# A wait on SyncE between the load of x and all other loads of a six-block decoder kernel

## The chip, the cores and the metric

The kernel runs on all 8 cores of one Trainium2 chip, with the batch split over the cores: each core handles two sequences of 64 tokens, 128 tokens in all, and exchanges nothing with the others. The metric is the device time in microseconds of the slowest core.

## The reference

Six blocks, each added to the running x (16 sequences, 64 tokens, 256 features, float32), each on a layernorm without weights. For the change only the first two matter:

```python
x = x + _L0_attn_ref(_layernorm(x), wq, bq, wk, bk, wv, bv, wo, bo)           # a: 16 heads of 16
x = x + _L0_xattn_ref(_layernorm(x), ctx_1024, pos, pos, Wq, Wkv, Wout, bout) # b: 32 heads of 8, rotary
x = x + _L0_ffn_ref(_layernorm(x), ...)      # c: router, 8 mixed bases, shared branch
x = x + _L1_attn_ref(_layernorm(x), w_qkv, w_o)                               # d: 16 heads of 128
x = x + _L1_xattn_ref(_layernorm(x), ctx_1024, mask, Wq, Wk, Wv, Wo)          # e: 16 heads over 8 key heads
x = x + _L1_ffn_ref(_layernorm(x), ...)      # f: 16 experts, 4 picked, and a shared one
```

Attention works within a sequence. The weights come to some 29 MB per core and have to be read once.

## The kernel before

The program is written out by hand for five engines, each with its own instruction stream in one function (sync, tensor, scalar, gpsimd, vector), and counting semaphores between them. A core holds its 128 tokens on the 128 partitions; x, 128 x 256, stays in SBUF, and each block's sum y in one PSUM bank. The weights lie in three SBUF regions, w_low, w_mid and w_own, of which some parts are written a second time once their first content is used up.

SyncE issues every DMA. Its program starts with x, which comes in one transfer with the small constants (`x_const`, line 384, semaphore `x_in`). Behind it, in this order and with no wait between them, come a_k, a_q, a_vo, ctx and b_kv (lines 385 and 386; `load` issues at line 382), the two bias rows, broadcast to all partitions (line 387), e_k, b_q, e_v, b_o, c_router, c_shared, c_g0, c_u0, c_g1, e0, c_u1, c_down, e1, the mask, d0 to d2, f_gate and f0. Only then does SyncE wait: for blocks that are finished, before it refills the parts of the regions.

Each load has a semaphore of its own, on which its reader waits. The readers of the first loads, in the order of the program:

- x: VectorE's layernorm of block a (statistics at L1276, centring at L1292, scaling at L1306 with rstd from GpSimd, L1180), TensorE's two transposes (L454), the copies to nT (L1316 on VectorE, L897 on ScalarE). In the meantime TensorE runs matmuls on a buffer of zeros, `busy`, whose results are not used: 6 before x is there and 6 more between the steps of the layernorm.
- a_k: TensorE's 4 products nT,w_low. They are followed by ScalarE and VectorE making k_var_a.
- a_q: the 4 products nT,w_own, and qT from them.
- then the scores (k_var_a,qT, 16 matmuls), a_vo (2 products w_low,nT), and with ctx and b_kv the keys of block b, 4 products w_own,w_low. These stand in TensorE's order ahead of the transposes of block a's exponentials (L509) and the products with v_diag_a. VectorE goes from the scores' maxima (L1321) and differences (L1329) through v_diag_a (L1342) and six small products for the mixture weights of block c (L1394 to L1399) to the normalisation of the attention (reciprocal L1350, product attn L1351).
- bias_rows: GpSimd adds the first row to x (L1189); TensorE then takes x into y (x_sb,ident).
- c_shared and c_g0: ScalarE rounds them to fp32r (w_hi, L897) between the copies of block b and its first exponential (L953).

Of the kernel before, what the change touches and what calls it, by code (L numbers as in the profile page):

```python
# [151 lines left out]
def decoder(nc, A, out):  # L152
    ctx = ExitStack()
    with ctx:
# [3 lines left out]
        def sem(name):  # L158
            return ctx.enter_context(nc.semaphore(name))
# [80 lines left out]
        x_in, ident_set, bias_in, late_in = sem("x_in"), sem("ident_set"), sem("bias_in"), sem("late_in")  # L240
# [39 lines left out]
        def w(name, lo, hi):  # L280
            reg, at, _ = PIECES[name]
            return region[reg][:, at + lo:at + hi]

        def landing(name):

            return (w_in[name], 16) if name in w_in else (w_in[next(first for first in SECOND if SECOND[first] == name)], 32)
# [41 lines left out]
        def rests_done(n, c):  # L328

            return sum(chunks for _, chunks, _, _ in SPLITS[:n]) + c + 1  # L330
# [47 lines left out]
        @block.sync  # L378
        def _(sp):
            def load(name):  # L380
                _, _, words = PIECES[name]
                sp.dma_start(w(name, 0, words), A["w_" + name]).then_inc(landing(name)[0], 16)

            sp.dma_start(x_const[:], A["x"]).then_inc(x_in, 16)
            for name in ("a_k", "a_q", "a_vo", "ctx", "b_kv"):
                load(name)
            sp.dma_start(bias_rows[:], A["bias_rows"].to_broadcast([P, 2, D])).then_inc(bias_in, 16)
            for name in ("e_k", "b_q", "e_v", "b_o", "c_router", "c_shared", "c_g0", "c_u0", "c_g1", "e0", "c_u1", "c_down", "e1"):
                load(name)
            sp.dma_start(mask_u8[:], A["mask"]).then_inc(late_in, 16)  # L390
            for name in [f"d{g}" for g in range(GROUPS_D - 1)] + ["f_gate", "f0"]:
                load(name)

            sp.wait_ge(y_full, 3)
            for name in ("e2", "e3"):
                load(name)
            sp.wait_ge(e_keys, 2)
            sp.wait_ge(e_vals, 2)
            sp.wait_ge(e_wo, KV_E // 2)
            load(f"d{GROUPS_D - 1}")  # L400
            for g in range(GROUPS_E):
                load(f"e_q{g}")

            for b in range(1, BLOCKS_F):
                _, at, words = PIECES[f"f{b}"]
                last_slot = min((at + words - 1) // (GROUP * 1024), GROUPS_D - 1)
                sp.wait_ge(d_v, last_slot + 1)
                sp.wait_ge(w_lo_done, rests_done(SPLIT_D + last_slot, GROUP - 1))
                load(f"f{b}")
            sp.wait_ge(x_kept, 3)  # L410
            sp.dma_start(out, x).then_inc(stored, 16)
            sp.wait_ge(stored, 16)
# [846 lines left out]
        def _(ve):  # L1259
# [72 lines left out]
            def narrow_softmax(h):  # L1332
                for part, (n, lo, _) in enumerate(h.parts):
                    if lo == 0:
                        narrow_max(h, n)
                    narrow_sub(h, part)
# [414 lines left out]
```

## Time and profile before

| | us |
|---|---|
| median of 2 runs | 142.25 |
| the two runs | 142.15 and 142.35 |
| the profiled execution | 142.22 |
| its span on the slowest core (core 7) | 140.5 |
| spans of cores 0 to 7 | 140.4, 140.2, 140.2, 140.1, 140.3, 140.4, 139.9, 140.5 |

The span goes from the first instruction to the last on a core; the time of an execution holds also what lies around it. TensorE is busy for 131.1 us of the span, VectorE 95.0, ScalarE 78.2, GpSimd 60.8. The chain of work that ended last lies 56% on TensorE, 26% on VectorE, 8% on ScalarE and 2% on DMA, all of this DMA being x. Each core reads 29.29 MB. Times in rows are microseconds from the span's start; a number in square brackets is the time for which the engine had been idle, and behind the arrow stands what released it.

### The profile page before, as it was taken

The numbers are of one execution on the slowest core, as the hardware profiler recorded it, in microseconds if no ns is written. First come the engines' busy times: TensorE is split into PE (matmuls) and PEld (weight loads), VectorE is DVE, ScalarE is ACT, GpSimd is POOL, SyncE is SP. The second block draws the span as 40 slices with busy tenths as digits, with TensorE's granted clock in tenths as the row PEclk, the third lists the DMA queues.
The fourth block names the chain that finished last, engine by engine and source line by source line (L and its number), as shares of the span: only waits on it lengthen the run. The fifth ranks groups of instructions, "written<-read, shape, count | busy, mean of one in ns | idle before, by whom it ended". The sixth has DMA issues, their size and how long they took to land.

```text
span 140.5 us, 3084 instructions; the slowest of 8 cores (139.9 to 140.5 us)
## 1 busy us (share of the span) xinstructions
PE 131.1 (93%) x1128; PEld 108.5 (77%) x1128; DVE 95.0 (68%) x260; ACT 78.2 (56%) x156; POOL 60.8 (43%) x89
## 2 busy tenths in 40 slices
PE   6799997899989989999999999999799989999992
PEld 2286694677677469999999867998447979999891
DVE  0859869956678452768875874247925789999951
ACT  4078277788653274725126271356573999895430
POOL 4602088917890004696704300697041054244440
PEclk9999999999999999999999999999999999999999
DMA  4999999999999999999999999981000000000001
GB/s 108 217 227 300 365 315 240 283 325 331 359 296 378 320 308 334 362 310 322 340 338 324 333 314 357 335 297 44 0 0 0 0 0 5 2 0 5 0 0 37
DMA packets 6062, 29.61 MB, mean 211 GB/s; under 512 B 928, under 2 KB 1440, under 8 KB 4640
## 3 DMA queue, kind: packets, MB, share of 16 engines
q1 hardware_dynamic: 6048, 29.42, 65.7%
q8 instruction: 9, 0.15, 0.4%
q14 instruction: 5, 0.04, 0.1%
HBM read 29.29 MB, written 0.13 MB: 209 GB/s over the span
## 4 chain that ended last, share of the span: by engine, by line
PE 56%; DVE 26%; ACT 8%; issue 5%; DMA 2%; POOL 1%; ACTq 0%; POOLq 0%; DVEq 0%
PE ps L418 52%; DVE f_parts L372 9%; DVE smax L1321 2%; DVE e L1329 2%; DMA x_sb<-in_x 2%; DVE f_g L1592 2%; PE ps L454 2%; ACT f_parts L897 1%; POOL rstd L1180 1%; DVE f_g_lo L1622 1%; DVE stats L1276 1%; ACT L1153 1%; ACT L1047 1%; PE ps L781 1%; PE ps L509 1%
## 5 line engine op out<-in xcount | busy, mean ns | idle before, releaser
L1197 POOL TENSOR_TENSOR w_lo<-w_mid,w_hi 128x256 fp32r<-128x256 f32 x31 | 23.8, 768 | 33.3 <-ACT w_hi L897 27.4
L418 PE MATMUL ps<-nT,w_mid 128*128 128x128 f32 x192 | 23.2, 277 | 0.3 <-DVE nT L1316 0.3
L418 PEld LDWEIGHTS ps<-nT,w_mid 128*128 128x128 f32 x192 | 22.1, 192 | 0.7 <-issue 0.4
L418 PE MATMUL ps<-f_parts,f_n_hi 128*128 128x352 f32 x72 | 16.8, 336 | 0.7 <-DVE f_parts L372 0.5
L372 DVE TENSOR_TENSOR f_parts<-w_mid,f_parts 128x352 fp32r<-128x352 f32 (+1 forms) x18 | 13.8, 766 | 0.4
L1180 POOL TENSOR_TENSOR rstd<-var,minus_half 128x1 f32<-128x1 f32 x6 | 3.6, 592 | 22.2 <-DVE var L1278 22.2
L418 PEld LDWEIGHTS ps<-f_parts,f_n_hi 128*128 128x128 f32 x72 | 11.9, 189 | 1.1 <-DVE f_parts L372 0.8
L897 ACT ACTIVATE f_parts<-w_mid 128x704 fp32r<-128x704 f32 x16 | 12.5, 791 | 0.0
L418 PE MATMUL ps<-nT,w_low 128*128 128x128 f32 x88 | 11.0, 279 | 0.2 <-DVE nT L1316 0.2
L418 PEld LDWEIGHTS ps<-nT,w_low 128*128 128x128 f32 x88 | 10.3, 192 | 0.6 <-issue 0.5
L1197 POOL TENSOR_TENSOR w_lo<-w_low,w_hi 128x256 fp32r<-128x256 f32 x12 | 8.7, 727 | 3.9 <-ACT w_hi L897 3.1
L897 ACT ACTIVATE w_hi<-w_mid 128x512 fp32r<-128x512 f32 (+2 forms) x12 | 9.1, 758 | 0.0
L1066 ACT ACTIVATE ps<-ps 128x256 f32<-128x256 f32 x4 | 1.5, 369 | 13.5 <-DVE ps L1532 13.5
L418 PE MATMUL ps<-f_parts,f_n_lo 128*128 128x352 f32 x36 | 8.9, 326 | 0.0
L1520 DVE COPY dk<-ps 128x512 f32<-128x512 f32 x4 | 2.8, 692 | 6.9 <-PE ps L418 6.9
L372 POOL TENSOR_TENSOR f_parts<-w_mid,f_parts 128x352 fp32r<-128x352 f32 (+1 forms) x6 | 7.1, 1182 | 0.7 <-ACT f_parts L897 0.3
L418 PE MATMUL ps<-busy 128*128 128x512 bf16 (+1 forms) x17 | 5.9, 480 | 1.5 <-DVE busy L1363 1.3
L418 PEld LDWEIGHTS ps<-f_parts,f_n_lo 128*128 128x128 f32 x36 | 6.3, 188 | 0.2 <-DVE f_n_lo L1576 0.2
L1153 ACT ACTIVATE f_silu<-ps,rstd 128x352 f32<-128x352 f32 x9 | 5.0, 555 | 2.5 <-PE ps L418 2.5
L1592 DVE SCALAR_TENSOR_TENSOR f_g<-f_silu,comb,ps 128x176 f32<-128x176 f32 x16 | 5.6, 395 | 0.2
L1288 DVE TENSOR_REDUCE total<-ps 128x1 f32<-128x256 f32 x4 | 1.7, 425 | 6.0 <-PE ps L418 6.0
L418 PEld LDWEIGHTS ps<-busy 128*128 128x128 bf16 x17 | 1.7, 114 | 5.0 <-issue 1.5
(264 smaller groups left out, 318.5 us busy)
## 6 DMA issues: line engine op xcount, KB each, us to landing
w_mid<-in_w_d SPq DMA_DIRECT2D x4, 2048.0 KB, 26.6
w_mid<-in_w_f SPq DMA_DIRECT2D x7, 1088.0 KB, 14.8
w_low<-in_w_e_q SPq DMA_DIRECT2D x4, 512.0 KB, 17.0
w_low<-in_w_c_g SPq DMA_DIRECT2D x2, 512.0 KB, 14.5
w_low<-in_w_c_u SPq DMA_DIRECT2D x2, 512.0 KB, 15.6
w_mid<-in_w_e SPq DMA_DIRECT2D x2, 512.0 KB, 17.7
w_low<-in_w_e SPq DMA_DIRECT2D x2, 512.0 KB, 9.3
w_own<-in_w_f SPq DMA_DIRECT2D x1, 960.0 KB, 35.6
```

The costliest lines, as they stand in the source:

```text
L372: engine.tensor_tensor(f_lo(b, lo, hi), w(f"f{b}", lo, hi), f_hi(b, lo, hi), ALU.subtract).then_inc(done, 1)
L418: return pe.matmul(o, lhsT, rhs, start=start, stop=stop, skip_group_check=True)
L454: pe.transpose(ps[:, 7 * k, 0:P], normed[:, k * P:(k + 1) * P], ident[:]).then_inc(ln_tr, 1)
L897: return act.activation(dst, src, ACT.Copy)
L1153: act.activation(f_silu[:, b % 2, :], ps[:, 2 + b % 2, 0:WIDE_F], ACT.Silu, scale=rstd[:]).then_inc(f_silued, 1)
L1180: pool.tensor_tensor(rstd[:], var[:], minus_half[:], ALU.pow).then_inc(rstd_done, 1)
L1197: pool.tensor_tensor(split_lo(n)[:, c], split_src(n)[:, c], split_hi(n)[:, c], ALU.subtract).then_inc(w_lo_done, 1)
L1288: small(ve.tensor_reduce(total[:], src, AX_X, ALU.add))
L1321: small(ve.tensor_reduce(smax[:, n, :].rearrange("p (t v) -> p t v", t=s3.shape[1]), s3, AX_X, ALU.max))
L1329: ve.tensor_tensor(e[:, n, :].rearrange("p (t v k) -> p t v k", t=tiles, k=S)[:, t0:t1], s3[:, t0:t1], bcast(mx, [P, t1 - t0, heads, S]), ...
L1520: ve.tensor_copy(dk[:].rearrange("p h b k -> p (h b k)"), ps[:, 3, :]).then_inc(d_k_out, 1)
L1592: last = ve.scalar_tensor_tensor(out=f_g[:, at:at + HID_F], in0=f_silu[:, b % 2, units], scalar=comb[:, expert:expert + 1], in1=bank[:, un ...
```

## The change

SyncE waits, directly behind the issue of x, until all of x has landed. The order of its DMAs and the programs of the other engines are as they were.

```diff
             sp.dma_start(x_const[:], A["x"]).then_inc(x_in, 16)
+            sp.wait_ge(x_in, 16)
             for name in ("a_k", "a_q", "a_vo", "ctx", "b_kv"):
                 load(name)
```

## Rows read from the trace of the kernel before

**Rows 1.** Spans and granted TensorE clock, two of the eight cores

```profile
core 4: 140.3 us, clock 1.000
...
core 7: 140.5 us, clock 1.000
```

**Rows 2.** The page: busy share of the DMA engines in 40 slices of 3.5 us

```profile
DMA  4999999999999999999999999981000000000001
```

**Rows 3.** Timeline of SyncE's queue: start us, issue us, tile<-input

```profile
0.81 0.38 SPq L384 DMA_DIRECT2D x_sb<-in_x  x1
1.23 0.42 SPq L382 DMA_DIRECT2D w_low<-in_w_a_k  x1
1.71 0.42 SPq L382 DMA_DIRECT2D w_own<-in_w_a_q  x1
...
3.11 0.43 SPq L382 DMA_DIRECT2D w_low<-in_w_b_kv  x1
3.59 0.43 SPq L387 DMA_DIRECT2D bias_rows<-in_bias_rows  x1
```

**Rows 4.** DMA issues of core 7: KB, us from issue to landing

```profile
w_low<-in_w_a_vo SPq DMA_DIRECT2D x1, 512.0 KB, 6.3
...
w_low<-in_w_b_kv SPq DMA_DIRECT2D x1, 384.0 KB, 7.9
...
w_low<-in_w_a_k SPq DMA_DIRECT2D x1, 256.0 KB, 3.5
w_own<-in_w_a_q SPq DMA_DIRECT2D x1, 256.0 KB, 4.7
bias_rows<-in_bias_rows SPq DMA_DIRECT2D x1, 256.0 KB, 9.5
...
x_sb<-in_x SPq DMA_DIRECT2D x1, 159.5 KB, 3.0
...
out<-x_sb SPq DMA_DIRECT2D x1, 128.0 KB, 1.7
```

**Rows 5.** Timeline of core 7: start us, us, engine, line, operation, idle before

```profile
3.83 0.43 DVE L1276 BATCH_NORM_STATS2 stats<-x_sb 128x6 f32<-128x256 f32 x1 [2.63 <-DMA x_sb<-in_x]
...
6.91 1.13 PE L418 MATMUL ps<-nT,w_low 128*128 128x128 f32 x8 [0.22 <-DVE nT L1316]
...
7.88 1.06 PE L418 MATMUL ps<-nT,w_own 128*128 128x128 f32 x8
...
11.15 1.13 PE L418 MATMUL ps<-w_own,w_low 128*128 128x128 f32 x8
...
12.38 1.41 PE L509 MATMUL ps<-ident,e 128*128 128x128 f32 x8
...
13.26 0.73 POOL L1189 TENSOR_TENSOR x_sb<-x_sb,bias_rows 128x256 f32<-128x256 f32 x1 [6.09 <-issue]
...
13.93 1.13 PE L418 MATMUL ps<-v_diag_a,eT 128*64 128x34 f32 x32
...
15.85 0.29 DVE L1351 TENSOR_TENSOR attn<-ps,srec 128x128 f32<-128x128 f32 x1
...
25.14 0.60 PE L509 MATMUL ps<-ident,e 128*128 128x128 f32 x4
```

**Rows 6.** Timeline of ScalarE on core 7, block b

```profile
22.23 1.06 ACT L897 ACTIVATE w_hi<-w_low 128x1024 fp32r<-128x1024 f32 x1 [0.21 <-DMA w_low<-in_w_c_g]
24.12 0.72 ACT L953 ACTIVATE e<-e,rstd 128x512 f32<-128x512 f32 x1 [0.84 <-DVE e L1329]
25.45 0.72 ACT L953 ACTIVATE e<-e,rstd 128x512 f32<-128x512 f32 x1 [0.60 <-DVE e L1329]
```

**Rows 7.** DMA issues of other cores: a_q on core 4, b_kv on core 5

```profile
w_own<-in_w_a_q SPq DMA_DIRECT2D x1, 256.0 KB, 5.6
...
w_low<-in_w_b_kv SPq DMA_DIRECT2D x1, 384.0 KB, 8.3
```

**Rows 8.** Windows of core 7: busy us (instructions) by engine, clock, DMA share, GB/s

```profile
8.00:11.00 3.00, 3.00 (x48) 2.25 (x46) 2.00 (x5) 2.67 (x6) 0.00 (x0) 1.00 0.99 196
14.00:18.00 4.00, 3.71 (x42) 2.75 (x43) 3.11 (x14) 0.98 (x4) 0.61 (x1) 1.00 1.05 362
```

## The prediction

> **What bounds the kernel now.** I read the spans of the cores first [rows 1]. Core 7 is the slowest of eight at 140.5 us; the profiled run took 142.22 us, so 1.72 us lie outside the span, and it stands 0.03 us under the median of 142.25 us. The sum below is made against 142.22 us and I leave what lies outside the span alone. Nothing crosses between the cores, so each core pays for its own loads and the slowest sets the time.
>
> Then the DMA row of the page [rows 2]: the DMA engines are busy (a 9 in every slice) from the second slice to the 27th, some 95 us. So the loads are one long backlog: what starts later lands later, by about the same amount, until the backlog ends. That alone costs nothing; what counts is how early each load lands before its reader. For this I went through the issues on SyncE [rows 3] and the time from issue to landing of each [rows 4], and set them beside the first users in the timeline [rows 5]. On core 7:
>
> x is issued at 0.81 and lands 3.0 later, at 3.81; VectorE starts the layernorm at 3.83. a_k: 1.23 + 3.5 = 4.73, first used by TensorE at 6.91, so 2.2 to spare. a_q: 1.71 + 4.7 = 6.41, used at 7.88, 1.5 to spare. b_kv: 3.11 + 7.9 = 11.01, used at 11.15, 0.1 to spare. bias_rows: 3.59 + 9.5 = 13.09, used by GpSimd at 13.26 after 6.09 us of idling. These are the five to look at. The first two are paced by the layernorm of x; b_kv already arrives as TensorE gets to it.
>
> **The change, part by part.** No instruction is moved; one wait stands in SyncE's program. Behind it on SyncE is every other load. It ends when x lands, 3.81 on core 7, with some 0.05 for SyncE to go on (VectorE needed 0.02). So a_k is issued at 3.86 instead of 1.23: every load behind it starts 2.6 us later.
>
> What is won back: a_k was queued behind x, and now finds the queue empty. A lone transfer's price is not in the trace. From below, the 128 KB store of the output took 1.7 us (a write, one that runs alone); from above a_k's own 3.5 us, queued behind x. x, a load with nothing ahead of it, took 3.0 us for 159.5 KB [rows 4] and is the nearest row; with 96 KB more I take 3.2, which is 0.3 won back. So landings come 2.3 us later; the ends are 0.8 (a_k in 1.7) and 2.6. Does x itself land sooner with nothing behind it? It was first in the queue before, so I take no gain; the rival below prices it.
>
> a_k lands at 4.73 + 2.3 = 7.03 against a use at 6.91: 0.1 us. a_q lands at 8.7 against 7.88: 0.8 us, on TensorE, and VectorE's chain of maxima and differences behind the scores is later by as much. The wait for a_q comes after that for a_k and takes it up.
>
> b_kv lands at 11.01 + 2.3 = 13.3 against a use at 11.15. Not all of 2.15 us counts, since TensorE has the probabilities of the first attention behind it in order. The path from there: eight matmuls on b_kv, 1.1 us (row 11.15), to 14.4; the exponentials, later by a_q's 0.8, are all there by then, so the eight transposes run without the waits that stretched them to 1.41 before: two times 0.60 (the four at 25.14), to 15.6; 32 matmuls on v_diag_a, 1.13, to 16.75; a reciprocal and the start of the last product on VectorE, 0.3, at 17.05. That product (attn, the second of two) began at 15.85 [rows 5]. So b_kv costs 1.2 us at this point, and it contains the 0.8 of a_q, not adds to it. In the profile before, that product sat behind six small products of the mixture weights on VectorE; they now run while TensorE is late, which is why part of the delay vanishes.
>
> Behind this the wait hits what is late next. bias_rows lands at 13.09 + 2.3 = 15.4, the GpSimd sum takes 0.73, to 16.1, and TensorE wants it after the 32 matmuls, at 16.75: covered by 0.6 us; a bias load slower than that costs its excess. c_g is the one load behind x, other than b_kv, at which an engine already waited [rows 6]: ScalarE idled 0.21 us for it and went on at 22.23. It now comes at 24.5, ScalarE would be there at 22.0 + 1.2 = 23.2, waits 1.3 and is done with the rounding at 25.6, while its next exponential is wanted at 24.12 + 1.2 = 25.3. The 0.3 between lands in 0.60 and more of idling that the exponentials have among them, so I cost it at nothing; if VectorE were not the one they wait for, it would cost 0.3. Loads further back are not waited for by any row shown. From there on the chain is computation on TensorE, VectorE and ScalarE with no load in it, so nothing gives the delay back.
>
> The other cores have the same program and other luck with the queue [rows 7]: a_q took 5.6 us on core 4, 0.9 longer than on core 7, and b_kv 8.3 on core 5, 0.4 longer. Before, this was hidden; now it is on the path. Core 4: 0.8 + 0.9 = 1.7 us on a span of 140.3 [rows 1]; core 5: 1.2 + 0.4 = 1.6 us. Core 7 gets 1.2 on 140.5. The slowest is then at 142.0, 1.5 us over the 140.5. Sum: 142.22 + 1.5 = 143.7 us, 1.0% slower. Its own range, from the ends of the lone transfer and of the queue's luck: 0.4 to 2.6 us slower, 142.6 to 144.8.
>
> **A rule to weigh.** In the trace a_k, a_q, a_vo and b_kv, 1408 KB together, were through only at 11.01 [rows 4], 9.8 us after a_k's issue, and between 8 and 11 us the queue moved 196 GB/s [rows 8]. The Trainium skill ("DMA: Bandwidth & Descriptors", section "Anatomy of one DMA — SWDGE (gpsimd) path") gives a DMA about 2.0 us of fixed cost plus its bytes over 436 GB/s; it is fitted on another issuing path. By an estimate from that page of the Trainium skill the 1408 KB behind the wait would have landed 5.3 us after it, at 9.2, and the change would cost nothing. The rows contradict it for this stretch, and the sum goes by them.
>
> **The rivals.** (a) Nothing seen: the queue was slow at first because x and the first loads came together on all cores, and behind the wait it runs as it does between 14 and 18 us, at 362 GB/s [rows 8]. Then a_k lands at 3.86 + 3.0 = 6.9, a_q 0.7 later at 7.6, and the 896 KB of a_vo and b_kv 2.5 after that, at 10.1: all in time. 142.2 us. For it speaks that rate; against it that b_kv's slow stretch lies at 8 to 11 us, long after x. (b) Faster: as (a), and x too lands sooner because nothing shares the DMA engines with it. The price is x's own flight: on a core where it took 2.5 instead of 3.0 us the layernorm would start 0.5 earlier and everything behind with it, so 141.7 us. It decides only where a_q lands within 4.07 us of x (7.88 less 3.81) and b_kv within 7.3; otherwise the loads eat it up. Against it: x was ahead in the queue. (c) The whole wait goes through: a_q as on core 4 and b_kv as on core 5 fall on the same core, or bias_rows and c_g outrun their covers; the full 2.6 us, with 0.3 from c_g, is 2.9: 145.1 us. For it speaks that b_kv has 0.1 us to spare. (d) The clock: TensorE idles up to 0.8 us before a_q and about 1.4 us before b_kv. The granted clock is 1.00, the 2.4 GHz level, in each stretch shown [rows 8], and no gap of that size stands in the trace. If it fell to 1.2 GHz behind such a gap, at most the 3.71 us of TensorE's work in 14 to 18 us would double: 143.7 + 3.7 = 147.4 us. The rule for this is in the Trainium skill ("TensorE: Matmul & The Clock Gate", section "Part 1: The HAM clock gate"): idling lets the clock fall to half. No row here shows it after a gap this short.
>
> **How the numbers follow.** Forecast 0.66 (143.7 us); (a) 0.13; (b) 0.05; (c) 0.13; (d) 0.03. The range of 142.1 to 145.0 us leaves out (b), (d), half of (c) and the thin ends of the forecast's own. About 2%, or 2.85 us (above 145.1 or below 139.4), is what a measurement of this kernel can tell from no change. Faster by that: nothing reaches it, 0.01. Slower: (d), half of (c), 0.09. Within: 0.90.
>
> **What would show it.** In the profile of the changed kernel: a_k issued right after x's landing, some 2.6 us later than before; TensorE's first matmul on a_k at 6.9 to 7.1; the first on w_own (a_q) waiting for a DMA and starting at 8.7 (8 to 9.7 over the cores); the first on ctx and b_kv (w_own, w_low) waiting for a DMA until about 13.3; the second product into attn at about 17; ScalarE waiting over 1 us for c_g at 24; and the distance between the two kernels' timelines constant from about 30 us to the end. It would be wrong if a_q and b_kv land in time, if x lands visibly sooner, if a later load is waited for, or if the clock leaves 1.00.

## The result

The changed kernel takes 143.44 us (median of 15 runs) against 142.27 us (14 runs) of the kernel before: a ratio of 1.0082, with a 95% interval of 1.0057 to 1.0106. That is 0.8% slower, 1.2 us, less than the 2% that count as a difference here. The profiled execution took 143.03 us. Its cores have spans of 141.2, 140.6, 140.2, 141.0, 139.9, 140.5, 140.3 and 141.1 us: core 4 is 0.4 shorter than it was, core 0 0.8 and core 3 0.9 longer. Line numbers are higher by one behind the new line.

The answers to [rows 1], [rows 2] and the chain of waits, of the changed kernel:

```profile
core 0: 141.2 us, clock 0.999
...
core 4: 139.9 us, clock 1.000
...
core 7: 141.1 us, clock 1.000
```

```profile
DMA  1889999999999989999999999993000000000001
GB/s 46 167 254 241 329 349 316 251 262 319 325 336 348 348 310 322 324 312 354 351 332 328 320 350 349 330 333 128 2 0 0 0 5 0 2 0 0 5 0 37
...
PE 56%; DVE 20%; ACT 8%; DMA 7%; issue 4%; POOL 1%; SPq 1%; ACTq 0%; POOLq 0%; DVEq 0%
```

The DMA engines move little in the first slice (1 where it was 4), and at the end of the backlog slices 27 and 28 read 9 and 3 where they read 8 and 1: the backlog ends about 0.3 of a slice later, some 1 us. The chain that ended last now has 7% DMA where it had 2%; 5 of these are b_kv.

SyncE's issues on core 0, the slowest, in the timeline (start us, us to issue, tile<-input), and under them the time from issue to landing, as in [rows 3, 4]:

```profile
0.81 0.38 SPq L384 DMA_DIRECT2D x_sb<-in_x  x1
...
3.17 0.33 SPq L382 DMA_DIRECT2D w_low<-in_w_a_k  x1
...
3.54 0.43 SPq L382 DMA_DIRECT2D w_own<-in_w_a_q  x1
...
4.01 0.43 SPq L382 DMA_DIRECT2D w_low<-in_w_a_vo  x1
...
4.96 0.43 SPq L382 DMA_DIRECT2D w_low<-in_w_b_kv  x1
```

```profile
w_low<-in_w_a_vo SPq DMA_DIRECT2D x1, 512.0 KB, 6.2
...
w_low<-in_w_b_kv SPq DMA_DIRECT2D x1, 384.0 KB, 7.6
...
w_low<-in_w_a_k SPq DMA_DIRECT2D x1, 256.0 KB, 2.9
w_own<-in_w_a_q SPq DMA_DIRECT2D x1, 256.0 KB, 3.6
...
x_sb<-in_x SPq DMA_DIRECT2D x1, 159.5 KB, 2.3
```

x lands 2.3 us after its issue, not 3.0. So the wait ends at 3.15 and not at 3.8, and the layernorm starts with it. Issue plus flight, as the median of the eight cores in either kernel:

| landing, us | x | a_k | a_q | a_vo | b_kv | bias_rows |
|---|---|---|---|---|---|---|
| before | 3.6 | 4.5 | 6.45 | 8.55 | 10.55 | 12.8 |
| changed | 3.1 | 5.95 | 6.9 | 10.05 | 11.5 | 13.85 |

The timeline of core 0 where [rows 5] showed core 7 before:

```profile
3.17 0.43 DVE L1277 BATCH_NORM_STATS2 stats<-x_sb 128x6 f32<-128x256 f32 x1 [1.97 <-DMA x_sb<-in_x]
...
6.26 1.13 PE L419 MATMUL ps<-nT,w_low 128*128 128x128 f32 x8 [0.22 <-DVE nT L1317]
...
7.22 1.09 PE L419 MATMUL ps<-nT,w_own 128*128 128x128 f32 x8
...
10.25 1.13 PE L419 MATMUL ps<-w_low,nT 128*128 128x256 f32 x4 [0.93 <-DMA w_low<-in_w_a_vo]
...
12.67 1.13 PE L419 MATMUL ps<-w_own,w_low 128*128 128x128 f32 x8 [1.07 <-DMA w_low<-in_w_b_kv]
...
13.64 1.04 PE L510 MATMUL ps<-ident,e 128*128 128x128 f32 x8
...
15.02 1.13 PE L419 MATMUL ps<-v_diag_a,eT 128*64 128x34 f32 x32 [0.34 <-ACT eT L898]
...
16.42 0.29 DVE L1352 TENSOR_TENSOR attn<-ps,srec 128x128 f32<-128x128 f32 x1
```

Up to a_q this core is ahead of where core 7 was, by 0.65 us at both places. Then TensorE waits twice, 0.93 us for a_vo and 1.07 for b_kv. Core 7 shows a third place, the bias row:

```profile
15.05 0.72 POOL L1190 TENSOR_TENSOR x_sb<-x_sb,bias_rows 128x256 f32<-128x256 f32 x1 [8.68 <-issue]
15.92 0.67 PE L419 MATMUL ps<-x_sb,ident 128*128 128x256 f32 x2 [0.54 <-POOL x_sb L1190]
```

How much of the delay is there by when? The start of TensorE's first w_low,attnT product, changed less before, is +1.08, +0.51, +0.07, +0.84, -0.35, +0.20, +0.39 and +0.62 us on cores 0 to 7. At block d's first product, 34 us later, it is +1.09, +0.53, +0.06, +0.85, -0.36, +0.18, +0.38 and +0.62, and the spans differ by +0.8, +0.4, 0.0, +0.9, -0.4, +0.1, +0.4 and +0.6. So in this execution the whole delay is made before 17 us, and the later waits of ScalarE for c_shared (0.3 to 1.1 us) and for f1 (0.9 to 2.1 us) change nothing.

Not every execution is like the profiled one. A core of the changed kernel sometimes has a mean granted clock of 0.988 or less, and its span is then 142.1 us or more where the other cores have a mean of 140.8. This is called a dip below. Where whole dies ran at a lower clock these cores are left out of all counts below; of the rest 9 of 124 had such a dip, in 6 of 15 executions.

### The profile page after: what moved, and what is told of

Same layout as the page of the kernel before. It is cut to its first block, busy times and chain, and to the rows that moved or that the text cites. A ratio compares the mean times of both kernels' runs of the same rounds, so it can differ in the third digit from the quotient of the medians.

```text
span 141.2 us, 3084 instructions; the slowest of 8 cores (139.9 to 141.2 us)
## 1 busy us (share of the span) xinstructions
PE 130.0 (92%) x1128; PEld 108.7 (77%) x1128; DVE 94.6 (67%) x260; ACT 78.4 (56%) x156; POOL 60.8 (43%) x89
## 4 chain that ended last, share of the span: by engine, by line
PE 56%; DVE 20%; ACT 8%; DMA 7%; issue 4%; POOL 1%; SPq 1%; ACTq 0%; POOLq 0%; DVEq 0%
PE ps L419 51%; DVE f_parts L372 9%; DMA w_low<-in_w_b_kv 5%; DVE f_g L1593 2%; DMA x_sb<-in_x 2%; DVE e L1330 1%; ACT f_parts L898 1%; DVE smax L1322 1%; POOL rstd L1181 1%; PE ps L455 1%; DVE f_g_lo L1623 1%; SPq L382 1%; PE ps L510 1%; ACT L1154 1%; ACT L1048 1%
## 5 line engine op out<-in xcount | busy, mean ns | idle before, releaser
L1067 ACT ACTIVATE ps<-ps 128x256 f32<-128x256 f32 x4 | 1.5, 368 | 11.3 <-DVE ps L1533 11.3
L1190 POOL TENSOR_TENSOR x_sb<-x_sb,bias_rows 128x256 f32<-128x256 f32 x2 | 1.4, 725 | 8.5 <-issue 8.2
## 6 DMA issues: line engine op xcount, KB each, us to landing
w_low<-in_w_c_g SPq DMA_DIRECT2D x2, 512.0 KB, 14.6
```

The costliest lines, as they stand in the source:

```text
L1067: act.activation(scores, scores, ACT.Exp, scale=float(P) ** -0.5).then_inc(d_exp, 1)
```

## The experiments

Twelve runs were made; run 11 is the changed kernel again and run 12 the kernel of run 6. In runs 1, 2, 9 and 10 two products read other words than they should, so these kernels leave out the right values of block a and keys of block b, 9 and 10 the right values of block b as well. For each run, "cores at full clock" are the spans of all cores of all executions whose mean clock was at least 0.995. Their mean says more than the time, which is that of the slowest of eight. The first four shared one chip, with a mean of 140.18 us for the kernel before (230 cores); the next four another, 140.30 (171 cores); the last four a third, 140.10 (276 cores).

**1 and 2. The two early readers taken off the loads.** In TensorE's program of the kernel before, and the same in the changed kernel:

```diff
-            pe.wait_ge(w_in["a_vo"], 16)
-            model_width(ps[:, 4, 0:D], lambda k: (nT[:, k, :], w("a_vo", k * D, (k + 1) * D))).then_inc(a_v, 1)
+            model_width(ps[:, 4, 0:D], lambda k: (nT[:, k, :], w("a_k", k * D, (k + 1) * D))).then_inc(a_v, 1)
...
-            pe.wait_ge(w_in["ctx"], 16)
-            pe.wait_ge(w_in["b_kv"], 16)
             for i in range(2 * KC):
-                last = mm(ps[:, 6, i * P:(i + 1) * P], w("b_kv", i * P, (i + 1) * P), ctxT, True, True)
+                last = mm(ps[:, 6, i * P:(i + 1) * P], w("a_k", i * P, (i + 1) * P), nT[:, 0, :], True, True)
...
+            pe.wait_ge(w_in["ctx"], 16)
+            pe.wait_ge(w_in["b_kv"], 16)
             last = mm(ps[:, 5, 0:D], ctxT, w("b_kv", 2 * D, 3 * D), True, True)
```

Without the wait:

> The kernel before, without the new wait, but block a's value product and block b's key product read the words of a_k (and nT in place of ctx) instead of a_vo and b_kv, so the two early waits for these loads are gone; every load is still issued. Theory A (the change costs what a_vo, b_kv and bias_rows land too late, less what x gains by landing sooner): without the new wait TensorE hardly waited for these loads, so within 0.3 us of before: 142.0 to 142.4. Rival B (the cost is TensorE's clock falling in gaps): the same. x lands as before, 3.3 to 3.9 us.

Measured: 142.34 us, ratio 1.0005 (0.9995 to 1.0015), cores at full clock 140.15. As expected.

With the wait:

> The same substitution with the new wait. Theory A: x at 3.0 to 3.2 us, no waits of TensorE for a_vo and b_kv, so the second product into attn starts 0.4 to 0.7 us earlier than in the kernel before (about 15.0); then bias_rows, landing at 13 to 15 us, holds the copy of x into y on some cores. Time 141.8 to 142.8, against 143.4 of the changed kernel. If a_vo and b_kv had nothing to do with it, it would stay at 143.4. Rival B: with the gaps gone the clock stays at 1.00 in all rounds and the scatter of the changed kernel (142.9 to 144.4) goes too; A says nothing on that.

Measured: 142.43 us in the profiled execution, but 143.71 as the median of 6, ratio 1.0100 (1.0073 to 1.0128); cores at full clock 140.51, two of 48 cores with a dip (0.988 and 0.976). The expectation of the first theory was missed, and so was that of rival B, which had the scatter and the dips gone. The distance to its control, run 1, is 0.36 us for a core. The whole change costs 0.8 with both kernels on one chip (140.89 against 140.10, run 11 below, on another chip than this run): taking a_vo and b_kv off their readers removes about half of it. The timeline of core 1 shows what took their place:

```profile
14.44 0.72 POOL L1189 TENSOR_TENSOR x_sb<-x_sb,bias_rows 128x256 f32<-128x256 f32 x1 [7.91 <-issue]
...
15.31 0.67 PE L419 MATMUL ps<-x_sb,ident 128*128 128x256 f32 x2 [0.57 <-POOL x_sb L1189]
...
22.30 1.06 ACT L897 ACTIVATE w_hi<-w_low 128x1024 fp32r<-128x1024 f32 x1 [1.22 <-DMA w_low<-in_w_c_shared]
...
24.52 0.71 ACT L953 ACTIVATE e<-e,rstd 128x512 f32<-128x512 f32 x1
```

TensorE stands 0.57 us for the bias row, ScalarE 1.22 for c_shared, and ScalarE's first exponential of block b then starts without having waited for VectorE, so ScalarE is late at that point. On core 7 TensorE waited 0.50 us for e_v. I changed the theory: what costs is the lateness of the whole backlog, and whichever load is taken off its reader hands the wait to the next. This execution alone doesn't show that, since it was one of the quick ones (core 1 has a span of 140.5 us); runs 9 and 10 test it.

**3 and 4. The wait moved down the list.** Behind a_q, and behind b_kv:

```diff
             sp.dma_start(x_const[:], A["x"]).then_inc(x_in, 16)
-            for name in ("a_k", "a_q", "a_vo", "ctx", "b_kv"):
+            load("a_k")
+            load("a_q")
+            sp.wait_ge(x_in, 16)
+            for name in ("a_vo", "ctx", "b_kv"):
                 load(name)
```

> The wait stands behind a_k and a_q instead of directly behind x: x, a_k, a_q, wait, a_vo and the rest. Theory A: x has transfers behind it again and lands at 3.3 to 3.9, so the gain is gone; a_vo is issued about 3.7 instead of 2.17 and the loads from it on land 1.0 to 1.5 us later than before, with b_kv's whole delay on the path: 143.0 to 144.0, no better than the changed kernel. If x lands at 3.1 here too, its early landing isn't due to an empty queue behind it, and the time should be near 142.6.

Measured: 142.52 us, ratio 1.0018 (1.0004 to 1.0033), cores at full clock 140.23, one of 96 cores with a dip. x landed at 3.5 to 3.8 on seven of the cores, as expected, but the cost was not: a_vo is issued at 3.67 instead of 2.17, and yet

```profile
3.67 0.33 SPq L382 DMA_DIRECT2D w_low<-in_w_a_vo  x1
```

```profile
w_low<-in_w_a_vo SPq DMA_DIRECT2D x1, 512.0 KB, 5.2
```

it lands at 8.87 on this core (core 0), where it landed at 8.87 before too, and at 7.6 to 9.8 over the cores (median 8.8, before 8.5). b_kv lands at 9.7 to 11.3 against 10.2 to 11.4. So a_vo, issued while the queue still had a_k and a_q to move, lost next to nothing: its later issue was made up by a shorter time in the queue. From 2.5 to 3.5 us the DMA engines of core 0 were busy here (share 0.73 and more), while in the changed kernel their share fell to 0.19 and then stood at 0.00 until 4.0. In these runs the loads of block a come late only where the wait lets the queue run dry.

```diff
             for name in ("a_k", "a_q", "a_vo", "ctx", "b_kv"):
                 load(name)
+            sp.wait_ge(x_in, 16)
             sp.dma_start(bias_rows[:], A["bias_rows"].to_broadcast([P, 2, D])).then_inc(bias_in, 16)
```

> The wait stands behind b_kv, ahead of bias_rows. SyncE gets there at 3.5 us, when x has landed or is about to: a wait of 0 to 0.4 us for loads with slack. Theory A: as before, 142.1 to 142.5, x at 3.3 to 3.9. A rival by which the wait as such (a semaphore wait in SyncE's stream, or any delay of the backlog) costs would show more than 0.5 us.

Measured: 142.41 us, ratio 1.0011 (0.9987 to 1.0036), cores 140.21. A wait on SyncE as such costs nothing that can be seen.

**5. A shorter wait, on a fill of GpSimd instead of x.**

```diff
-            sp.wait_ge(x_in, 16)
+            sp.wait_ge(zeroed, 4)
```

> SyncE waits, behind x, for a fill by GpSimd that is done at about 2.4 us instead of for x at 3.1: about 1.2 us of delay for a_k and everything behind, not 1.9. In the executions recorded so far x lands at 3.0 to 3.2 in the changed kernel and at 3.3 to 3.9 in the one before. Theory A (x lands sooner because nothing follows it within some 2.4 us; the whole backlog is later by the delay, less that gain, and this costs): x lands at 3.0 to 3.3, loads 0.7 us earlier than in the changed kernel, 142.4 to 142.9, about half of the change's cost. If x needs an empty queue until it has landed, x is at 3.3 or later and nothing is gained.

Measured: 142.72 us, ratio 0.9977 (0.9940 to 1.0013). The kernel before scattered much on this chip: seven of its 171 cores at full clock took 141.9 us or more, and one more core had a dip (0.954), the only one of the kernel before in these twelve runs. The cores at full clock, 140.37 against 140.30, show no gain; without those seven it is 140.37 against 140.22. None of the 100 cores with the shorter wait had a dip. x landed at 3.0 to 3.2 with a_k issued at 2.41 (first row), so nothing need be held back until x has landed. x had left the queue before that: on core 0 the DMA engines' share is 0.07 from 2.5 to 3.0 us and 0.00 from 3.0 to 3.5. But a_k took longer for it, as the second row says, and was there at 5.6 to 6.5 all the same, no sooner than at an issue of 3.17:

```profile
2.41 0.33 SPq L382 DMA_DIRECT2D w_low<-in_w_a_k  x1
```

```profile
w_low<-in_w_a_k SPq DMA_DIRECT2D x1, 256.0 KB, 3.3
```

a_vo came 0.8 us sooner (8.4 to 9.7), b_kv not at all (11.1 to 12.0). Why a_k and b_kv gain nothing of a 0.8 us earlier issue these runs don't tell. On core 1:

```profile
12.01 1.13 PE L419 MATMUL ps<-w_own,w_low 128*128 128x128 f32 x8 [1.13 <-DMA w_low<-in_w_b_kv]
```

All eight cores wait for b_kv here, 0.6 to 1.1 us, and none for a_vo, and yet this kernel costs 0.1 us for a core where the changed kernel costs 0.8. So a wait of about 1 us for b_kv is nearly covered, by x's earlier landing among other things. What the changed kernel has besides is the wait for a_vo, with bias_rows 0.5 and c_shared 0.6 us later than here. Which of these carries how much was not separated.

**6 and 12. TensorE's gaps filled.** The changed kernel with matmuls on zeros ahead of the two waits:

```diff
+            keep_busy(3, 6, D)
             pe.wait_ge(w_in["a_vo"], 16)
...
+            keep_busy(4, 6, D)
             pe.wait_ge(w_in["ctx"], 16)
```

> The changed kernel with idle-time matmuls on the buffer of zeros added on TensorE: 3 (256 columns) ahead of the wait for a_vo and 4 ahead of the wait for ctx and b_kv, 0.3 and 0.5 us of work that lies in the gaps. Rival B (clock): 7 of 16 recorded executions of the changed kernel have a core at a mean clock of 0.988 or less, none or few of before; filling the gaps takes these away and the median falls from 143.4 to 143.1. Theory A: the dips have another place or cause, the median stays at 143.2 to 143.8, and cores whose loads come in time lose up to 0.3 us.

Measured: the six executions with all cores at full clock took 143.42 to 143.97 us, ratio 1.0038 (0.9992 to 1.0085), cores at full clock 141.18, no dip on 82 cores: not the 143.1 of rival B. The changed kernel had to stand beside it, so both ran again on one chip.

> The changed kernel again, for comparison on this chip with the run below: 142.9 to 144.0, and a mean clock of 0.988 or less on a core in a good part of the executions (7 of 16 at first, or 9 of 124 cores that were not on a disturbed die).

Measured: 143.58 us, ratio 1.0092 (1.0057 to 1.0128), cores at full clock 140.89 against 140.10, dips on 5 of 96 cores.

> The changed kernel with the added matmuls on zeros once more, beside the changed kernel on one chip. Rival B (TensorE's gaps before a_vo and b_kv let the clock fall): no core with a mean clock of 0.988 or less (0 of 82 at first), while the run above has them. If both have them alike, or neither, the added work doesn't tell. Cores at full clock 0.2 to 0.5 us longer than in the run above (141.18 against 140.79 at first, on another chip).

Measured: 143.58 us, ratio 1.0093 (1.0078 to 1.0108), cores at full clock 140.90, dips on 0 of 92. Over both chips 14 of 220 cores dip without the added work and 0 of 174 with it. That points to the gaps as what lets the clock fall now and then. It is not settled: side by side on one chip it is 5 of 96 against 0 of 92, and the other counts are from different chips. The expectation of a cost of 0.2 to 0.5 us at full clock was missed (140.90 against 140.89), and the filled kernel was no shorter: its executions with all cores at full clock have a median of 143.48 us, those of the changed kernel 143.16. Why the time is longer when the cores' mean is the same these runs don't tell. The profiled execution of the changed kernel here has such a dip on core 0: TensorE's timeline, then its windows (busy us and instructions by engine; the granted clock is the third number from the end):

```profile
8.31 0.91 PE L419 MATMUL ps<-k_var_a,qT 32*64 32x128 f32 x32
10.69 1.68 PE L419 MATMUL ps<-w_low,nT 128*128 128x256 f32 x4 [1.47 <-DMA w_low<-in_w_a_vo]
12.17 0.63 PE L567 MATMUL ps<-ident,sines 128*128 128x128 f32 x2
12.60 1.91 PE L419 MATMUL ps<-w_own,w_low 128*128 128x128 f32 x8
14.30 1.16 PE L510 MATMUL ps<-ident,e 128*128 128x128 f32 x8
```

```profile
10.00:11.00 1.00, 0.31 (x1) 0.30 (x2) 0.97 (x3) 0.00 (x0) 0.00 (x0) 1.00 1.09 204
11.00:12.00 1.00, 1.00 (x4) 0.77 (x3) 0.96 (x3) 0.00 (x0) 0.00 (x0) 0.57 0.98 122
12.00:13.00 1.00, 1.00 (x5) 0.83 (x4) 0.62 (x3) 0.52 (x2) 0.00 (x0) 0.50 1.53 113
13.00:14.00 1.00, 1.00 (x7) 1.00 (x6) 0.83 (x6) 0.98 (x4) 0.00 (x0) 0.50 0.35 86
14.00:15.00 1.00, 1.00 (x9) 1.00 (x8) 0.37 (x2) 0.30 (x1) 0.06 (x1) 0.72 1.04 307
```

TensorE was idle for 1.47 us behind the scores, and from about 11.1 to 14.6 it had 0.50, the 1.2 GHz level: the product on a_vo took 1.68 us instead of 1.13, that on b_kv 1.91 instead of 1.13. The length of a gap alone does not decide it. Core 1 of the same execution had two gaps, 0.95 and then 1.67 us, and stayed at 1.00:

```profile
13.28 1.13 PE L419 MATMUL ps<-w_own,w_low 128*128 128x128 f32 x8 [1.67 <-DMA w_low<-in_w_b_kv]
```

**7 and 8. b_kv's products moved back.** In the changed kernel, and in the kernel before, the key products stand behind the products with v_diag_a:

```diff
-            pe.wait_ge(w_in["ctx"], 16)
-            pe.wait_ge(w_in["b_kv"], 16)
-            for i in range(2 * KC):
-                last = mm(ps[:, 6, i * P:(i + 1) * P], w("b_kv", i * P, (i + 1) * P), ctxT, True, True)
-            last.then_inc(bk_mm, 1)
             probs_transposes(HA, 0)
...
                 narrow_values(HA, part)
+            pe.wait_ge(w_in["ctx"], 16)
+            pe.wait_ge(w_in["b_kv"], 16)
+            for i in range(2 * KC):
+                last = mm(ps[:, 6, i * P:(i + 1) * P], w("b_kv", i * P, (i + 1) * P), ctxT, True, True)
+            last.then_inc(bk_mm, 1)
```

> The changed kernel with TensorE's key products on ctx and b_kv moved behind the products with v_diag_a, where they are needed some 3 us later. Theory A as first stated (a_vo and b_kv on the path): b_kv's wait goes, the time falls by 0.3 to 0.7 us to 142.8 to 143.1. Theory A' (what costs is the whole backlog: bias_rows, e_v, c_shared, c_g and the f blocks are later too, and take b_kv's place): 143.2 to 143.8, no gain.

Measured: 144.34 us in the one execution with all cores at full clock; ratio 1.0153 (1.0040 to 1.0266), from this one and one with dips; 25 cores at full clock, 141.69, dips on 9 of 34. No gain, and longer than either theory had it.

> The same move in the kernel before, without the wait. Both theories: b_kv arrives in time there, so only the order counts: up to 1.1 us of matmuls leave the stretch ahead of the transposes, and up to that lands behind the products with v_diag_a, partly in the idle 0.5 us before attn. 141.9 to 142.7. It is the base for the run with the wait.

Measured: 143.19 us in the one execution with all cores at full clock, which gives no interval; 34 cores at full clock, 141.08 against 140.30 of the kernel before. The move costs 0.8 us by itself, more than the 0.4 expected at most: TensorE reaches the products at 14.5 to 15.0 us and does them in the chain's way. By the cores, the wait costs 0.6 us here too, with b_kv (there at 11.5 to 12.9) no longer waited for. That goes with the whole backlog as the cause, but with so few executions it shows no more than that, and the nine dips in run 7 are a cost of their own.

**9 and 10. The backlog's lateness bought back.** The substitutions of run 2, and b_kv cut to 1 KB:

```diff
-            for name in ("a_k", "a_q", "a_vo", "ctx", "b_kv"):
+            for name in ("a_k", "a_q", "a_vo", "ctx"):
                 load(name)
+            sp.dma_start(w("b_kv", 0, 2), A["w_b_kv"][:, 0:2]).then_inc(landing("b_kv")[0], 16)
...
-            last = mm(ps[:, 5, 0:D], ctxT, w("b_kv", 2 * D, 3 * D), True, True)
+            last = mm(ps[:, 5, 0:D], ctxT, w("a_k", D, 2 * D), True, True)
```

> The changed kernel with the early value and key products on a_k's words, as in the run before, and with b_kv cut from 384 KB to 1 KB (its other reader takes a_k's words too), so that everything behind it in the backlog comes about as early as in the kernel before (384 KB at some 250 GB/s are 1.5 us). Left out: the right values and keys of blocks a and b. Theory A' (the change costs by the lateness of the whole backlog, and gains by x's earlier landing): with the lateness bought back the gain of x alone is left, 0.4 to 0.6 us: 141.6 to 142.0, and no dips of the clock. Rival (the wait costs by something other than lateness): it stays at 142.6 or more.

Measured: 142.07 us, ratio 0.9985 (0.9959 to 1.0010), cores at full clock 139.91, no dip on 94. Bias_rows is there at 11.6 to 12.8 us and e_k at 13.3 to 15.3, as early as before; c_shared, at 19.4 to 21.1, is still some 0.8 later.

> The same cut of b_kv and the same products on a_k's words without the new wait: the control of the run above. All theories: no load was waited for in the kernel before but c_g by ScalarE, so landing 1.5 us sooner gives nothing: 142.1 to 142.5, x at 3.3 to 3.9.

Measured: 142.29 us, ratio 0.9993 (0.9968 to 1.0018), cores 140.11. So with the backlog nearly on time the wait no longer costs, it gains 0.20 us for a core where run 2 against run 1 lost 0.36: the sign turns, as the theory says, but the gain is less than the 0.4 to 0.6 of the expectation, and the interval of run 9's time still includes no change. The timeline of TensorE in the run with the wait shows where the rest of x's gain went, on core 5, where x landed at 3.0:

```profile
1.26 4.45 PE L420 MATMUL ps<-busy 128*128 128x512 bf16 x10 [1.26 <-DVE busy L1364]
5.50 0.63 PE L456 MATMUL ps<-ident,normed 128*128 128x128 f32 x2
5.92 0.63 PE L420 MATMUL ps<-busy 128*128 128x256 bf16 x2
6.46 1.51 PE L420 MATMUL ps<-nT,w_low 128*128 128x128 f32 x8
```

The ten filler matmuls ahead of the transposes end at 5.7, and the normed x, ready at 5.17, waits for TensorE. On core 7 before, with x at 3.83, they ended in time. On four of the eight cores (3, 5, 6 and 7) the product on a_k starts at 6.46 us, 3.36 to 3.47 behind x instead of 3.1; cores 0 and 2 waited 0.34 and 0.41 us for a_k. The same ten matmuls end at 5.1 to 5.4 on the other four cores, at the same granted clock of 1.00 in the rows; why they take 3.8 us on one core and 4.45 on another is not shown. The profile of the changed kernel has the same on five cores (1, 2, 3, 4 and 7), where the product on a_k starts at 6.46 too. No kernel of this study is faster than the kernel before by more than its interval. Fewer filler matmuls together with the wait were not tried.

## Why the prediction came out as it did

The time, 143.4 us, is 0.3 from the 143.7 forecast and inside the range, and the mechanism named for it is the right one: the loads come later and TensorE waits in block a. Its steps did worse than the sum. The executions without a dip have a median of 143.1 us, so the late loads cost 0.8 us of the 1.5 forecast; the dips of the clock, which the sum left out, bring the rest of the measured 1.2.

- **What bounds the kernel, the backlog.** Right. It ends about 1 us later, and 9 and 10 show that its lateness is what costs: with most of it bought back the wait costs nothing.
- **x lands when it did.** Missed, and the largest miss. It was argued that x is first in the queue. It lands at 3.1 instead of 3.6 (medians), so the layernorm and the end of the wait are both 0.5 us earlier. The rival (b) had this mechanism, priced at 0.5; alone it would have needed the loads on time.
- **A lone a_k takes 3.2 us; landings 2.3 us later.** Mis-sized. It took 2.7 to 3.0 us over the cores (2.7 on core 7). The landings are later by 1.5 (a_k), 0.45 (a_q), 1.5 (a_vo), 0.95 (b_kv) and 1.05 us (bias_rows), not by one amount. The 196 GB/s of [rows 8] was the lowest value among the eight cores: between 8 and 11 us they moved 196 to 287 before and 239 to 267 in the changed kernel, core 7 itself 246.
- **a_q costs 0.8 us.** Missed: it was waited for on one core in eight, for 0.3 us. **a_vo** was left out of the sum, and it is the load that seven cores wait for, 0.2 to 1.3 us. The place in the program was named wrongly by one load. Its row on core 7 before was this:

```profile
9.88 1.13 PE L418 MATMUL ps<-w_low,nT 128*128 128x256 f32 x4
```

With a landing of 2.17 + 6.3 = 8.47 it had 1.4 us to spare, less than the 2.3 by which the prediction moved every landing, so its own figures had a wait of 0.9 there. It measured 0.82 on core 7.
- **b_kv: 2.15 late, 1.2 of it on the path.** The wait for it was 0.2 to 0.3 us on four cores and 1.1 on core 0; its share on the path was 0.86 there (16.42 against 15.56 for the second product into attn, both on core 0). The reckoning of that path from b_kv's landing fits: 12.67 + 3.75 = 16.42, where the forecast had 3.75 from 13.3 to 17.05.
- **bias_rows covered by 0.6 us.** Missed on one core: core 7 stood 0.54 us for it.
- **c_g, 1.3 us of waiting and no cost.** No cost in the profiled execution, right; the wait was 0.2 to 1.0 us, and 0.3 to 1.1 for c_shared ahead of it, which the prediction did not see. In run 2 these waits reached the exponential on core 1.
- **The slowest core adds 0.3 us to core 7.** The kind is right. In the profiled execution the spans lie between 139.9 and 141.2 us where they were within 0.6, and the slowest of eight pays 0.7 us where the mean core pays 0.35.
- **Rivals.** (a) and (c) did not happen. (d), the clock, did, on some cores: the prediction gave it 3 in 100 and 3.7 us; it came on 14 of 220 cores, in 11 of 27 executions, and cost 1.3 to 2.8 us in twelve of them, 3.5 and 5 us on the cores whose mean clock was 0.976 and 0.965. It had been judged by the absence of such gaps in the trace before, which is no evidence about gaps that the change makes. The Trainium skill ("TensorE: Matmul & The Clock Gate", section "Part 1: The HAM clock gate") has the two levels and the fall on idling. The trace agrees on the levels, 0.50 against 1.00; a fall came behind 1.47 us of idle time on one core, and none behind 1.67 us on another. The median of 143.4 holds some of it: its executions without a dip have a median of 143.1 us (nine, the profiled one among them), the six with one took 144.0 to 147.5.
- **The fixed cost of a DMA from the Trainium skill** ("DMA: Bandwidth & Descriptors", section "Anatomy of one DMA — SWDGE (gpsimd) path"), set aside in the prediction, fits x's lone flight: an estimate of 2.4 us by that page, 2.2 to 2.3 measured. For a_k that page of the Trainium skill gives an estimate of 2.6 against 2.7 to 3.0. For a_vo and b_kv, with others ahead, it stays too low: by that page of the Trainium skill an estimate of 5.3 us for the whole 1408 KB, and 8.4 measured from the end of the wait to b_kv's landing (3.1 to 11.5).

That these misses nearly cancel (x 0.5 us better, a_q and b_kv better, a_vo and the clock worse) is luck, and makes the 143.7 look better founded than it was.

## What to carry to other kernels

A wait between the first load and the rest gives the first load a shorter flight and takes the queue's idle time from everything behind it; it can pay only where the loads behind have more slack than that, and less if filler work ends later than the new landing needs. In these runs a later issue made a load of the first block late only where the queue ran dry: look at when the queue is empty, not at when a DMA is issued. When one late load is taken off its reader, look for the next one in the same backlog before counting the gain.

## What was not expected of the hardware

- A 159.5 KB load lands 2.2 to 2.4 us after its issue with nothing issued behind it (56 cores in seven profiles), and mostly 2.5 to 3.1 with a_k issued 0.4 us behind, though it was first in the queue in both; in this second case single cores of the profiles reach from 2.2 to 3.2. It is as short with a_k issued 1.6 us behind (2.2 to 2.4, run 5).
- a_vo, issued 1.5 us later behind a_k and a_q, landed at 8.87 on core 0, where it landed at 8.87 before.
- 1.47 us of idle time of TensorE was followed by some 3.5 us at half the clock on core 0 of one execution. Gaps of 0.95 and 1.67 us on core 1 of the same execution left it at 1.00, as did 0.93 and 1.07 on core 0 of the first profile.
